# Block transposes moved from the DMA queues to TensorE, and the last two heads of attention interleaved with four projections

**Profile.** One profiled execution on the slowest core, in us unless ns is written; L12 is line 12 of the kernel. 1 busy time (PEld: TensorE's weight loads), 2 busy tenths in 40 slices (PEclk: granted clock), 3 DMA queues, 4 the chain that ended last, 5 costly groups with the idle time before them and its releaser, 6 DMA issues.

```text
span 1546.0 us, 31352 instructions; the slowest of 8 cores (1538.2 to 1546.0 us)
## 1 busy us (share of the span) xinstructions
PE 1412.0 (91%) x9256; PEld 812.0 (53%) x9256; DVE 1157.2 (75%) x3052; ACT 793.8 (51%) x1642; POOL 205.5 (13%) x374
## 2 busy tenths in 40 slices
PE   3668999999999999999999999967899999999996
PEld 1445556666656566566566666534344444444442
DVE  4868878778778778777787787775477777777777
ACT  3771667767776777777677677777000100101101
POOL 1000121212212202112112112121100000000000
PEclk9999999999999999999999999968999999999998
DMA  9544424624625535345337246954844334233222
GB/s 253 198 96 75 83 57 61 117 43 75 106 47 83 88 58 90 70 73 93 62 57 117 49 70 105 156 96 107 245 116 140 95 112 134 95 137 96 96 55 82
DMA packets 181732, 154.13 MB, mean 100 GB/s; under 512 B 164384, under 2 KB 164384, under 8 KB 173376
## 3 DMA queue, kind: packets, MB, share of 16 engines
q0 software_dynamic: 15840, 89.73, 26.3%
q1 hardware_dynamic: 165728, 62.40, 18.7%
HBM read 132.19 MB, written 29.36 MB: 104 GB/s over the span
## 4 chain that ended last, share of the span: by engine, by line
PE 68%; DVE 13%; issue 8%; ACT 5%; DMA 3%; SPq 1%; POOL 0%; DVEq 0%; ACTq 0%; POOLq 0%
PE P L394 32%; PE P L486 14%; PE P L500 12%; PE P L428 5%; PE P L445 5%; ACT XB L783 2%; DVE T L531 2%; DMA QN<-xb 2%; DVE QN L614 1%; DVE T L534 1%; ACT LNXT L753 1%; DVE XB L654 1%; DVE QR L541 1%; DVE QST L548 1%; DVE XB L657 1%
## 5 line engine op out<-in xcount | busy, mean ns | idle before, releaser
L394 PE MATMUL P<-WH,LNXT 128*128 128x384 bf16 x4096 | 763.7, 328 | 54.4 <-ACT LNXT L753 25.7
L394 PEld LDWEIGHTS P<-WH,LNXT 128*128 128x128 bf16 x4096 | 396.5, 98 | 323.3 <-issue 74.7
L783 ACT ACTIVATE XB<-P 128x512 bf16<-128x512 f32 (+3 forms) x640 | 331.0, 522 | 16.1 <-PE P L428 12.6
L788 ACT ACTIVATE S4B<-XB 128x512 bf16<-128x512 bf16 (+3 forms) x379 | 219.5, 579 | 54.6 <-ACT XB L783 2.1
L428 PE MATMUL P<-QFM,KFM 128*128 128x512 bf16 (+3 forms) x640 | 226.3, 360 | 4.7 <-ACT XB L783 3.6
L486 PE MATMUL P<-LNXT,WH 128*128 128x512 bf16 x1024 | 226.1, 382 | 3.2 <-DMA WH<-attn_sc 3.2
L500 PE MATMUL P<-SW,L2F 128*128 128x512 fp8e4 x1024 | 223.3, 379 | 0.0
L531 DVE TENSOR_TENSOR T<-P,CS 128x256 f32<-128x256 f32 x256 | 107.5, 420 | 115.3 <-PE P L394 114.0
L834 POOL TENSOR_TENSOR S4B<-S4B,TRI 128x128 bf16<-128x128 bf16 x160 | 80.8, 506 | 691.0 <-ACT S4B L788 688.8
L486 PEld LDWEIGHTS P<-LNXT,WH 128*128 128x128 bf16 x1024 | 100.7, 98 | 126.1 <-issue 7.1
L500 PEld LDWEIGHTS P<-SW,L2F 128*128 128x128 bf16 x1024 | 100.3, 98 | 120.7
(11 more groups left out here) (100 smaller groups left out, 1078.6 us busy)
## 6 DMA issues: line engine op xcount, KB each, us to landing
WH<-wqkv POOLq DMA_DIRECT2D x16, 1536.0 KB, 15.7
X<-xb POOLq DMA_DIRECT2D x9, 1024.0 KB, 5.1
out<-X POOLq DMA_DIRECT2D x9, 1024.0 KB, 4.5
XB<-fwt POOLq DMA_DIRECT2D x16, 512.0 KB, 9.0
LNXT<-wout POOLq DMA_DIRECT2D x16, 512.0 KB, 12.6
attn_sc<-AFM SPq DMA_DIRECT2D x15, 512.0 KB, 5.0
XB<-xb SPq DMA_DIRECT2D x7, 1024.0 KB, 5.5
WH<-attn_sc POOLq DMA_DIRECT2D x13, 512.0 KB, 5.7
```

The lines of the kernel that those rows point to most:

```text
L394: mm = t.matmul(PQ[m % 2][:, 0:384], LNXT[:, m * E + kc * 128:m * E + (kc + 1) * 128], WH[par][:, kc * 384:(kc + 1) * 384], start=(kc == 0 ...
L783: s.activation(S2B[u % 4][:, 0:nj], PS[u % 4][:, 0:nj], ACTF.Square).then_inc(s2, 1)
L788: s.activation(S4B[u % 8][:, 0:nj], S2B[u % 4][:, 0:nj], ACTF.Square).then_inc(s4, 1)
```

**Timings so far.**

| | before |
|---|---|
| time, median of 3 runs | 1546.75 us (1544.71 to 1547.72) |
| profiled execution's own time | 1547.57 us |
| span of its slowest core (of 8: 1538.2 to 1546.0) | 1546.0 us |
| TensorE matmul busy | 1412.0 us, 91%, 9,256 matmuls |
| VectorE busy | 1157.2 us, 75% |
| ScalarE busy | 793.8 us, 51% |
| GpSimd busy | 205.5 us, 13% |
| queue with the DMA transposes (q1) | 165,728 packets, 62.40 MB, 18.7% of 16 engines |

**Task.**

```python
# per sequence: x is [2048, 2048] (f32), 16 heads of 128
h  = _layernorm(x)
q, k, v = split(h @ w_qkv)                    # rope on q and k, then a layernorm per head
a  = (q @ k.T) ** 4                           # causal: tril(a)
o  = (a / a.sum(-1)) @ v                      # heads side by side
x  = x + _layernorm(o @ w_out)
bw = where(w >= 0, 1, -1) * mean(abs(w), 1)   # binarized weight
x  = x + _layernorm(_layernorm(x) @ bw.T + bias)
```

**Modification.** Every DMA transpose is replaced by four matmuls of 128 columns with the identity into one PSUM bank, which VectorE or ScalarE reads out. In the heads these turns go through bank 3 of PSUM (so the scores have three banks, not four): eight for q and k of a head (`turn`, read by `tev`, which also applies gain and bias) and four for its attention rows (`rowturn`, `rowev`). The class `Turns` places them behind the quarters of the projection. Attention steps left over at the end of a pass are carried into the next one. Heads 14 and 15 are run by rows, interleaved, and the projection of token blocks 0 to 3 is cut into pieces of four matmuls (`part`) and put between them. In the row stage, TensorE turns blocks 3 to 15 (`turn_rows`). The output weight is narrowed to bf16 in DRAM early, memory is laid out anew, and the sum of absolute weights is cut into four instructions a plane.

```diff
+TAIL = H - 2
+ROWS = [(H - 2, 0), (H - 1, 0), (H - 2, 1), (H - 2, 2), (H - 2, 3), (H - 1, 1), (H - 1, 2),
+        (H - 1, 3)]
+FIRST = 4
+REST = 20
+START = [REST + 4 + 18 * c for c in range(FIRST - 1)]
...
+def score_bank(u):
+    return u % 3 if u < 40 * TAIL else u % 2
+def squared_by_vector(u):
+    return u >= 40 * TAIL + 14 and u % 2 == 1
...
+class Turns:
+    def __init__(self):
+        self.jobs = collections.deque()
+        self.clock, self.flight, self.begun = 0, None, 0
+    def add(self, job):
+        self.jobs.append((self.clock + 1, job))
+    def place(self, now=False):
+        self.clock += 1
+        if self.flight and (now or self.clock >= self.begun + 2):
+            yield read_out(self.flight)
+            if self.flight[0] == "rowturn" and self.flight[2] == NB - 1:
+                yield ("spill", self.flight[1], NB - 1, 0)
+            self.flight = None
+        if not self.flight and self.jobs and (now or self.jobs[0][0] <= self.clock):
+            self.flight, self.begun = self.jobs.popleft()[1], self.clock
+            yield self.flight
...
+    def watch(step):
+        if step[0] == "epi" and step[3] == 1:
+            turns.add(("rowturn", step[1], step[2], 0))
+        return step
...
         for m in range(MC):
...
+            while normed < min(MC, (m + 1) * 16 / 13):
+                yield ("norm", p - 1, normed, 0)
+                normed += 1
+                if normed % 4 == 0:
+                    turns.add(("turn", p - 1, normed // 4 - 1, 0))
+                    turns.add(("turn", p - 1, normed // 4 - 1, 1))
             for q in range(4):
...
+                while m == 0 and carry:
+                    yield watch(carry.pop(0))
+                    if q < 3 and carry and carry[0][0] == "pv":
+                        break
+                yield ("qkv", p, m, q)
+                yield from turns.place()
+                while ia < len(ua) and done < total * (4 * m + q + 1) / 64 - 1e-6:
                     done += ua[ia][0]
-                    yield ua[ia][1]
+                    yield watch(ua[ia][1])
                     ia += 1
...
+def tail_steps():
...
+    for c, start in enumerate(START, 1):
+        for n in range(16):
+            put(start + (13 * n + 6) // 16, ("part", c, n // 4, n % 4))
...
+            def turn(step):
+                kind, h, a, k = step
+                bank = TURN[turn_bank[step]]
+                if turn_before[step]:
+                    read_out_of(w, turn_before[step])
...
+                if kind == "turn":
+                    w.wait_ge(qn, 32 * h + 8 * a + 8)
+                    source, first = QN, k * N + a * 512
+                elif kind == "rowturn":
+                    w.wait_ge(oh, 4 * row_at(h, a) + 4)
+                    source, first = U, OUT_AT[h % 2] + a * 512
...
+                for n in range(4):
+                    o = first + n * 128
+                    mm = t.matmul(bank[:, n * 128:(n + 1) * 128], source[:, o:o + 128],
+                                  IDENT[:], start=True, stop=True)
+                mm.then_inc(tt, 1)
...
+                        if nb == 1 and 1 <= c < MC - 2:
+                            turn_rows(c + 2)
...
+                elif kind == "tev" and read_by_vector(("turn", h, a, bb)):
+                    w.wait_ge(*turned(("turn", h, a, bb)))
+                    w.wait_ge(ps, 40 * (h - 1))
+                    v.tensor_scalar((QFM, KFM)[bb][par][:, a * 512:(a + 1) * 512],
+                                    TURN[turn_bank["turn", h, a, bb]], GAM[:], BET[:],
+                                    AOT.mult, AOT.add).then_inc(tev, 1)
...
-            for c in range(MC):
-                w.wait_ge(l2c, c + 1)
-                w.wait_ge(pc, 4 * (c - 2))
-                y.dma_start_transpose(
-                    AP(L2F[c % 3], 0, [[KC * 128, 128], [128, 16], [1, 128]]),
-                    AP(LN2C[c % 2], 0, [[E, 128], [128, 16], [1, 128]])
-                ).then_inc(d_l2[c % 3], 16)
```

More of the change, by code:

```diff
@@ L1 @@
+import collections
 import contextlib
@@ L24 @@
 LAG = 4
-BLAG = 2
 def by_partition(table):
@@ new lines, in read_by_vector, with read_out @@
+def read_by_vector(job):
+    return job[0] == "turn" and (job[1] < H - 1 or job[3] == 0)
+def read_out(job):
+    return ({"turn": "tev", "rowturn": "rowev", "l2turn": "l2ev"}[job[0]],) + job[1:]
+def steps():
+    turns, carry = Turns(), []
+    def watch(step):
+        if step[0] == "epi" and step[3] == 1:
+            turns.add(("rowturn", step[1], step[2], 0))
+        return step
+    for p in range(1, H):
+        ua = list(attention_steps([(p - 2, i) for i in range(NB)])) if p >= 2 else []
@@ L114, in steps @@
         total = sum(weight for weight, _ in ua)
         done, ia, normed = 0.0, 0, 0
-        if 1 <= p <= H:
-            yield ("stats", p - 1, 0, 0)
-        for m in range(MC):
[L119 to L128, removed]
-            for q in range(4):
-                if p < H:
-                    yield ("qkv", p, m, q)
-                while ia < len(ua) and done <= total * (4 * m + q + 1) / 64:
+        last = p == H - 1
@@ L144, in steps @@
-            if p == H - 1 and 1 <= m <= 11:
-                yield ("wout", m - 1, 0, 0)
[L146 to L155, removed]
+            if p == 1 and m == 3:
+                for kind in ("fwsign", "fwabs", "fwsum", "fwstore"):
+                    for q in range(4 if kind == "fwsum" else 1):
+                        yield (kind, 0, q, 0)
@@ new lines, in steps @@
+            if m == 4 and p + 1 < H:
+                yield ("fwload", p + 1, 0, 0)
+            if m == 5:
+                yield ("fwsign", p, 0, 0)
+            if m == 6:
+                yield ("fwabs", p, 0, 0)
+            if 7 <= m <= 10:
+                yield ("fwsum", p, m - 7, 0)
+            if m == 8 and last:
+                yield ("early", 0, 0, 0)
+            if m == 12:
+                yield ("fwstore", p, 0, 0)
+            if m in (7, 14) and 3 <= p < 11:
+                yield ("narrow", 2 * (p - 3) + m // 14, 0, 0)
@@ new lines, in steps, with put, norms, closed @@
+            if last and 1 <= m <= 11:
+                yield ("wout", m - 1, 0, 0)
+        carry = [step for _, step in ua[ia:]]
+    while carry:
+        yield watch(carry.pop(0))
+    for _ in range(8):
+        yield from turns.place(now=True)
+    for m in range(11, MC):
+        yield ("wout", m, 0, 0)
+    yield ("xload", 0, 0, 0)
+    yield from tail_steps()
+def tail_steps():
+    at = collections.defaultdict(list)
+    def put(k, *what):
+        at[k] += what
+    def norms(a, b):
+        return [("norm", H - 1, m, 0) for m in range(a, b)]
+    put(-1, ("stats", H - 1, 0, 0), ("alpha", 0, 0, 0), *norms(0, 2), ("alev", 0, 0, 0))
+    put(0, ("alpha", 1, 0, 0), *norms(2, 4), ("alev", 1, 0, 0))
+    for g in range(4):
+        put(1 + 2 * g, ("turn", H - 1, g, 0), ("turn", H - 1, g, 1))
+        if g < 3:
+            put(1 + 2 * g, *norms(4 * g + 4, 4 * g + 6))
+        put(2 + 2 * g, ("tev", H - 1, g, 0), ("tev", H - 1, g, 1))
+        if g < 3:
+            put(2 + 2 * g, *norms(4 * g + 6, 4 * g + 8))
+    put(4, ("xload", 1, 0, 0))
+    put(8, ("xload", 2, 0, 0))
+    put(9, ("xload", 3, 0, 0))
+    for g in range(3):
+        put(1 + 2 * g, ("part", 0, 0, g))
+        put(2 + 2 * g, ("part", 0, 1, g))
+        put(10 + 2 * g, ("part", 0, 2, g))
+    put(REST, *[("part", 0, nb, 3) for nb in range(3)])
+    put(REST + 1, *[("part", 0, 3, g) for g in range(4)])
+    put(REST + 1, *[("pstat", 0, nb, 0) for nb in range(3)])
+    put(REST + 2, ("pstat", 0, 3, 0), ("paggr", 0, 0, 0))
+    put(REST + 3, ("pres", 0, 0, 0))
+    put(REST + 4, ("pout", 0, 0, 0), ("rows", 0, 0, 0))
+    put(REST + 5, ("pnorm", 0, 0, 0))
+    for c, start in enumerate(START, 1):
+        for n in range(16):
+            put(start + (13 * n + 6) // 16, ("part", c, n // 4, n % 4))
+            if n % 4 == 3:
+                put(start + 1 + (13 * n + 6) // 16, ("pstat", c, n // 4, 0))
+        put(start + 13, ("paggr", c, 0, 0))
+        put(start + 14, ("pres", c, 0, 0))
+        put(start + 15, ("pout", c, 0, 0))
+        put(start + 16, ("pnorm", c, 0, 0))
+    put(60, ("swload", 0, 0, 0))
+    put(72, ("rows", 1, 0, 0))
+    def closed(k):
+        return (REST < k <= REST + 3
+                or any(start + (13 * 12 + 6) // 16 - 1 <= k <= start + 14 for start in START))
+    jobs, k = collections.deque(), -1
+    yield from at.pop(-1)
+    k = 0
+    def behind(k):
+        for step in at.pop(k, []):
+            yield step
+            if step[0] == "pnorm" and step[1] < FIRST - 1:
+                jobs.extend((k + 2, ("l2turn", step[1], g, 0)) for g in range(4))
+        if jobs and jobs[0][0] <= k and not closed(k):
+            job = jobs.popleft()[1]
+            yield job
+            yield read_out(job)
+            if job[0] == "rowturn":
+                yield ("spill", job[1], job[2], 0)
+                if job[1:3] == (H - 1, 0):
```

(247 more changed lines are left out.)

396 lines of the change are left out of this document (193 added, 203 removed).

**Predicted.** TensorE was taken to bound the kernel before and after. Heads +40 + 96 + 15 - 30 = +121 us, with -24 from the last two heads and row stage about 97, trimmed to 80: 1625 us, range 1560 to 1670.

**Outcome.** Change in run time: +29.9%.

The changed kernel takes 2012.09 us (median of 4) against 1547.24 us; the ratio is 1.2988, interval 1.2932 to 1.3044. The forecast was 1625 us, range 1560 to 1670.

The account below looks back on a forecast made before the run.

Parts of the forecast that it names:

- the wait for the norms: Heads: the turn needs the fourth norm, so TensorE stands 1.6 us, four times a head, 96 us in 15 heads.
- the attention rows: Heads: turns of the attention rows add some more waits behind VectorE, put at 15 us.
- because some waits overlap: Whole kernel: the summed loss of about 97 us is trimmed to 80 for overlapping waits.
- the last two heads: Last two heads: with four projection blocks moved in, the stretch takes 105 us in place of 86, 19 more.
- The row stage: Row stage: 55 us of projection leave, and turning 13 blocks with 208 matmuls adds 12 us.
- Turning matmuls: Heads: 48 turning matmuls a head add 2.7 us, or 40 us for 15 heads.
- Waits at the end of a head: Heads: carrying last steps into the next head gives back most of 2.6 us idle time, some 30 us.

**Why the prediction had the right side and less than a fifth of the size.**

**The main cause.** TensorE and VectorE each work through their instructions in order, and the change puts a turn as little as one quarter of a projection (0.65 us) behind the VectorE step that makes its data. VectorE reaches that step only after the rope of the block before. In the head passes TensorE stood 298 us at the turns, and its granted clock fell from 1.00 to 0.89. With the same turns placed 4 to 8 quarters later the kernel took 1650.2 us in place of 2012.1, the head passes 975 us in place of 1341, the waits 42 us, at a clock of 1.00. With the waits alone put into the kernel before, and no turning matmul, it took 1794.6 us in place of 1547.

**Right: the wait for the norms.** The prediction read from the trace of before that the norm ends 1.6 us after the quarter of a projection behind which its turn stands, four times a head, and made 96 us of it. With the waits alone put into the kernel before, this wait was 97.3 us, 58 times 1.7 us; in the changed kernel it was 121.9 us, 60 times 2.0 us. Such a wait can be read before the change is made, from two lines of two engines in one timeline.

**The step that failed: the attention rows.** "Some more waits behind VectorE, say 15 us" was not worked out, and was 158.5 us: 55 waits of 2.9 us. This term alone was 144 us short. Most of it was there to be read in the kernel before: with the waits alone put into it, the attention rows cost 105.1 us, 55 waits of 1.9 us. In the changed kernel the scaling of the rows stands in VectorE's list behind rope and its statistics (1.9 us in one stretch of its trace, 515.96 to 517.84), a piece of the weight sum (0.67), a norm (0.59) and often a read-out (0.80). With these read-outs moved to ScalarE the mean wait fell only from 2.74 to 2.40 us, so what else made it longer is open. The sum was then cut from 97 to 80 us "because some waits overlap"; no row stood behind that, and the two waits came to 280 us where 111 were foreseen.

**The step that was missing: the clock.** The sum had no term for it. Of the +440 us in the head passes, 298 are waits at the turns and about 32 the turning matmuls (24 us for three quarters of them, in a run with one matmul in place of four), and 37 of other waits went. The rest, 440 - 298 - 32 + 37 = 147 us, is time in which TensorE was busy with the work that it had before, at a granted clock of 0.89, a mix of the two levels of 2.4 and 1.2 GHz. The trace shows most of it directly: the 4,096 projection matmuls, the same in both kernels, kept TensorE busy for 879.9 us and not 763.7, at 357 ns each and not 328. It went with the waits: with the turns placed later the clock was 1.00 and such a matmul took 328 ns again. One gap can be followed: after the wait of 2.45 us that ends at 519.87 us, the granted clock read 0.50 from 521.5 to 523 us, with TensorE busy throughout, and 1.00 again from 525. That the short turning matmuls pull the clock down was ruled out: with a quarter of them left the clock stayed at 0.89, and with all of them, later, it was 1.00. The Trainium skill, "TensorE: Matmul & The Clock Gate", Part 4, says of transposes in TensorE's transpose mode that the full clock does not engage for them; these turns are plain matmuls with the identity, and no run here shows such an effect. The Trainium skill, same page, Part 1, has "activity releases the throttle", and with that rule the traces agree: 1.00 in the run with 42 us of such waits, 0.89 in the one with 298.

**Wrong in sign: the last two heads.** The forecast was 105 us in place of 86: 97 us of work, four projections moved in from the row stage among it, and 8 us of waits. They took 154 us. TensorE was busy for 112 of them, at a clock of 0.88, and idle for 42. The row stage fell by 44 us, from 459 to 415, where 43 were foreseen. So this part of the change costs 24 us where the prediction had it win 24. The waits were on VectorE and ScalarE, up to 5.5 us long. In one of them ScalarE's squaring was 4.6 us late, and ScalarE itself had waited 4.3 us for VectorE's statistics, to take a square root. This is read from the trace; no run tried it. Placing the turns of the heads later did not help here: the stretch still took 159 us.

**The small terms.** Turning matmuls: 40 us foreseen, about 32 measured. Waits at the end of a head, given back by carrying its last steps on: 30 foreseen. Of the 37 us of waits that went, only the wait for GpSimd's masks, once at the end of a head, is of that kind: 19.6 us. The other 17.6 (20.8 us for ScalarE's values, of which 3.2 stayed) seem to come from another part of the change: in the trace of before, two of these waits in most heads follow a VectorE instruction of 2.29 us, the weight sum, which the change cuts into pieces of 0.67. No run tried either part alone.

**What is left.** The kernel with later turns is still 102 us slower than the one before: +74 in the heads and +28 behind them. In the heads it still has 42 us of waits at the turns, 15 us of score matmuls waiting for ScalarE to square the scores, which the three score banks could explain (not tested), and the turning matmuls. The DMA transposes that the change removes cost TensorE next to nothing: in the head passes of the kernel before, its only wait behind one of them, for the gain on the turned keys, was 0.3 us.

**What to carry to other kernels.**

When work moves onto an engine that bounds a kernel and works in order, its place matters more than its cost: here about 32 us of matmuls came with a loss of 440 because they stood as little as 0.65 us behind their producer's step in the common list, and the engine that makes their data was 2 to 3 us behind on average. For every new wait, find in the trace of before when the producer gets to that step, with all that stands ahead of it in its list, and put the consumer that much later. Then count the gaps once for their length and again for the clock.

**What was not expected of the hardware.**

Gaps of 2 to 3 us on average, some eight in a head of 90 us (60 + 55 waits in 15 passes), stood beside a granted clock of 0.89 in the head passes, where the kernel before has 1.00. With 202 us of such waits in the passes it was 0.96, with 298 us 0.89, and after a single gap of 2.45 us it read 0.50 for a stretch. Single gaps of this length had not been expected to cost clock.

A read-out of 128x512 f32 from PSUM with gain and bias took VectorE 0.80 us (27 of them, 21.7 us, from 400 to 700 us). In the kernel before, the same two factors on 128x2048 of bf16 from SBUF took VectorE 0.82 us (queries) to 0.90 us (keys): a quarter of the elements for about the same time.
